# A gated linear-attention layer whose outputs are turned by DMA instead of by TensorE, with three steps reordered

## The diff under test

`turn_o` is gone. ScalarE writes the high half of `og` in token order (`og_hi`), VectorE the low half (`og_lo`), and the sync engine turns each by one DMA transpose into `ot_hi` and `ot_lo`. On VectorE `okn` (the normalised key product) comes ahead of the gating of chunks 0 and 1, and the gating of chunks 2 and 3 moves behind the next pair's first `gate` step. On ScalarE the first softmax chunk comes ahead of the first value copy. On TensorE, in the middle pairs, the projection of s (`nxt[2]`) moves from ahead of `chunk_states` to behind `ok_before`, and the first value projection (`nxt[3]`) from ahead of `turn_ok` to behind it.

```diff
+            def turn_outputs(it):
+                b, p = divmod(it, PAIRS)
...
+                for src, ready, dst, loaded in ((og_hi, og_hi_ready, ot_hi, ot_hi_loaded), (og_lo, og_lo_ready, ot_lo, ot_lo_loaded)):
+                    sp.wait_ge(ready, it + 1)
+                    sp.dma_start(dst[:, 2 * p:2 * p + 2, :].rearrange("p h (c t) -> p (h c) t", t=TOK), src,
+                                 transpose=True).then_inc(loaded, 16)
...
-            def act_keep_o(it, p, split=2):
-
-                act.wait_ge(og_turned, it + 1)
-                act.wait_ge(wo_split, split)
-                nc.scalar.copy(ot_hi[:, bass.ds(p * 2, 2), :], ps[:, 6:8, :]).then_inc(ot_hi_ready, 1)
+            def act_keep_o(it):
+
+                act.wait_ge(og_ready, primed(it + 1))
+                act.wait_ge(ot_hi_loaded, primed(16 * it))
+                nc.scalar.copy(og_hi.rearrange("p (h c d) -> p h c d", h=2, c=NCH),
+                               og.rearrange("p c h d -> p h c d")).then_inc(og_hi_ready, 1)
...
                 if nxt:
                     nxt[2]()
+                    if turn_x or not before:
+                        nxt[3]()
+                act.wait_ge(top_ready, it + 1)
+                act_softmax(j, (0,))
+                if nxt and before and not turn_x:
                     nxt[3]()
-                act.wait_ge(top_ready, it + 1)
-                act_softmax(j, (0, 1))
+                act_softmax(j, (1,))
                 if nxt:
                     nxt[4]()
                 act_softmax(j, (2, 3))
...
-            def keep_o_low(it, p):
-
-                dve.wait_ge(ot_hi_ready, it + 1)
-                nc.vector.tensor_tensor(ot_lo[:, bass.ds(p * 2, 2), :], ps[:, 6:8, :],
-                                        ot_hi[:, bass.ds(p * 2, 2), :], ALU.subtract).then_inc(ot_ready, 1)
+            def keep_o_low(it):
+
+                dve.wait_ge(og_hi_ready, it + 1)
+                dve.wait_ge(ot_lo_loaded, primed(16 * it))
+                nc.vector.tensor_tensor(og_lo.rearrange("p (h c d) -> p h c d", h=2, c=NCH), og.rearrange("p c h d -> p h c d"),
+                                        og_hi.rearrange("p (h c d) -> p h c d", h=2, c=NCH),
+                                        ALU.subtract).then_inc(og_lo_ready, 1)
...
                     sum_key_states(it, j)
-                    if before:
-                        norm_and_gate(it - 1, 1 - j, (0, 1))
 
                 dve.wait_ge(ok_done, it + 1)
                 dve.wait_ge(cinv_ready, primed(it + 1))
                 nc.vector.tensor_tensor(okn, ps[:, turned, :], cinv, ALU.mult).then_inc(okn_ready, 1)
+                if before:
+                    norm_and_gate(it - 1, 1 - j, (0, 1))
                 if turn_x:
-                    norm_and_gate(it - 1, 1 - j, (0, 1))
-                if before:
                     norm_and_gate(it - 1, 1 - j, (2, 3))
...
                 if nxt:
-                    dve.wait_ge(og_ready, primed(it))
+                    dve.wait_ge(og_half_ready, primed(it))
                     nxt[1]()
+                if before and not turn_x:
+                    norm_and_gate(it - 1, 1 - j, (2, 3))
+                if nxt:
                     nxt[0]()
                     running_sum_first(it + 1, 1 - j)
+                    dve.wait_ge(og_ready, primed(it))
                     nxt[2]()
...
-                    nxt[2]()
+                    if not before:
+                        nxt[2]()
                     chunk_states(it, j)
                     ok_within(it, j)
                     ok_before(it, j)
-                if next_b is None:
-                    nxt[3]()
+                    nxt[2 if before else 3]()
 
                 turn_ok(it, j)
-                if next_b is not None:
+                if before:
                     nxt[3]()
                 nxt[4]()
-                if before:
-                    turn_o(it - 1)
                 nxt[5]()
                 turn_pv(it, j)
...
-                pe.wait_ge(ot_ready, primed(it))
+                outputs_loaded(it)
                 pe.wait_ge(wo_split, 2)
-                heads(0, H1 - 4)
-                turn_o(it)
-                heads(H1 - 4, H1 - 2)
-                pe.wait_ge(ot_ready, primed(it + 1))
+                heads(0, H1 - 2)
+                outputs_loaded(it + 1)
                 heads(H1 - 2, H1).then_inc(wo_done, 1)
```

More of the change, by code:

```diff
@@ L165, in build_program @@
         ws_dp = view(C)
+        at[0] = (at[0] + 7) // 8 * 8
+        og_hi, og_lo = (view(NCH * DV).bitcast(f16) for _ in range(2))
         at[0] = 0
@@ L204, in build_program @@
             pv_ready pv_turned pc_ready b_done b_masked o_done ssq1_ready total2_ready var1_ready
-            gain_ready og_ready og_turned ot_hi_ready ot_ready wo_done
+            gain_ready og_half_ready og_ready og_hi_ready og_lo_ready ot_hi_loaded ot_lo_loaded wo_done
             wu_loaded wu_mixed wd_loaded w2_loaded scales_ready wu_done wu_high_ready wu_scaled wd_done wd_copied wd_stage dn_hi_ready x4_staged x4_turned
@@ L222, in build_program @@
          pv_turned, pc_ready, b_done, b_masked, o_done, ssq1_ready, total2_ready, var1_ready, gain_ready,
-         og_ready, og_turned, ot_hi_ready, ot_ready, wo_done, wu_loaded, wu_mixed, wd_loaded, w2_loaded, scales_ready, wu_done, wu_high_ready,
+         og_half_ready, og_ready, og_hi_ready, og_lo_ready, ot_hi_loaded, ot_lo_loaded, wo_done, wu_loaded, wu_mixed, wd_loaded, w2_loaded, scales_ready, wu_done, wu_high_ready,
          wu_scaled, wd_done, wd_copied, wd_stage, dn_hi_ready, x4_staged, x4_turned, xt4_ready, xt4_lo_ready,
@@ L233, in build_program @@
                   cinv_ready, pc_ready, total2_ready, var1_ready, k4t_copied, q4t_copied,
-                  res_ready, b_masked, ot_ready, og_ready)
+                  res_ready, b_masked, og_half_ready, og_ready, ot_hi_loaded, ot_lo_loaded)
         def primed(count):
@@ L335, in _ @@
             sp.dma_start(wo_raw, a["w_out1"]).then_inc(wo_loaded, 16)
+            def turn_outputs(it):
+                b, p = divmod(it, PAIRS)
+                if p == 0 and b:
+                    sp.wait_ge(wo_done, b)
+                if it < 2:
+                    sp.wait_ge(wo_split, it + 1)
+                for src, ready, dst, loaded in ((og_hi, og_hi_ready, ot_hi, ot_hi_loaded), (og_lo, og_lo_ready, ot_lo, ot_lo_loaded)):
+                    sp.wait_ge(ready, it + 1)
+                    sp.dma_start(dst[:, 2 * p:2 * p + 2, :].rearrange("p h (c t) -> p (h c) t", t=TOK), src,
+                                 transpose=True).then_inc(loaded, 16)
             for b in range(1, BATCH):
@@ L340, in _ @@
                              x[:, bass.ds(b, 1)].rearrange("p a c n -> p (a c n)")).then_inc(xs_staged, 16)
+                for p in range(PAIRS):
+                    turn_outputs((b - 1) * PAIRS + p)
             def stage_x4(b):
@@ L354, in _ @@
             last = (BATCH - 1) * PAIRS
+            turn_outputs(last)
+            turn_outputs(last + 1)
             sp.wait_ge(vg_done, (last + 3) * NCH)
@@ L358, in _ @@
                 sp.dma_start(dst, src).then_inc(w2_loaded, 16)
+            for p in range(2, PAIRS - 2):
+                turn_outputs(last + p)
             sp.wait_ge(vg_done, (last + 7) * NCH)
             sp.dma_start(wd_raw, a["w_down"]).then_inc(wd_loaded, 16)
+            for p in range(PAIRS - 2, PAIRS):
+                turn_outputs(last + p)
             for b in range(BATCH - 1):
@@ L626, in act_pair @@
                 if before:
-                    act_keep_o(it - 1, p - 1, 2 - j)
+                    act_keep_o(it - 1)
                 if nxt:
@@ L649, in act_batch @@
                     act_squares1(it + (PAIRS - 1), range(NCH))
-                    act_keep_o(it + (PAIRS - 1), PAIRS - 1)
+                    act_keep_o(it + (PAIRS - 1))
             def act_up_high(i):
@@ L667, in act_last_pair @@
                 act_up_high(3)
-                act_keep_o(it - 1, PAIRS - 2)
+                act_keep_o(it - 1)
                 act_up_high(4)
@@ L673, in act_last_pair @@
                 act_up_high(7)
+                act_keep_o(it)
                 for n in range(4):
@@ L677, in act_last_pair @@
                                    ps[:, n % 2, :]).then_inc(wd_copied, 1)
-                act_keep_o(it, PAIRS - 1)
             first = act_project_steps(0, 0)
@@ L1072, in norm_and_gate @@
                                                               ALU.mult, ALU.mult)
+                    if c == 1:
+                        last.then_inc(og_half_ready, 1)
                 if chunks[-1] == NCH - 1:
                     last.then_inc(og_ready, 1)
-            def keep_o_low(it, p):
-                dve.wait_ge(ot_hi_ready, it + 1)
-                nc.vector.tensor_tensor(ot_lo[:, bass.ds(p * 2, 2), :], ps[:, 6:8, :],
-                                        ot_hi[:, bass.ds(p * 2, 2), :], ALU.subtract).then_inc(ot_ready, 1)
+            def keep_o_low(it):
```

(18 more changed lines are left out.)

## The program it belongs to

```python
z = cumlogsumexp(s, axis=2); g = exp(z_prev - z); p = exp(s - z)
hk = hk * g + k p^T;  ok = q . hk              # first recurrence, over tokens
pv = softmax(ok, axis=-1)
hv = hv * g + p v^T;  o = pv . hv              # second recurrence
o = o * rsqrt(mean(o*o) + EPS) * g_norm_weight
o = o * (g * sigmoid(g))                       # g = x @ Wg
return o.reshape(b, t, 16 * 128) @ Wo
```

## Baseline

| What | Value |
|---|---|
| the profiled execution, its time / its span | 1147.54 us / 1145.7 us |
| PE busy / DVE busy / ACT busy | 1077.9 (94%) / 857.9 (75%) / 610.9 us (53%) |
| PE's granted clock over the span | 0.988 |
| share of the chain that ended last: PE / DVE / ACT / issue | 72% / 15% / 6% / 5% |
| start of the first query projection in two middle pairs, one behind the other | 508.49 and 528.00 us |
| one 512 KB load to landing (L339's queue, xs from x) | 3.2 us |

### One profiled run, no edit

One profiled execution on the slowest core, in us unless ns is written; L12 is line 12 of the kernel. 1 busy time (PEld: TensorE's weight loads), 2 busy tenths in 40 slices (PEclk: granted clock), 3 DMA queues, 4 the chain that ended last, 5 costly groups with the idle time before them and its releaser, 6 DMA issues.

```text
span 1145.7 us, 23699 instructions
## 1 busy us (share of the span) xinstructions
PE 1077.9 (94%) x8760; PEld 684.3 (60%) x8760; DVE 857.9 (75%) x1768; ACT 610.9 (53%) x1868; POOL 103.9 (9%) x67
## 2 busy tenths in 40 slices
PE   6788888978999999999999999999999999999998
PEld 4423233335567677766767866666867666666665
DVE  5985577797888887688888388888478888485445
ACT  4877897875555553255554155555145555333332
POOL 1200000000321001010100001010000103100001
PEclk9899999998999999999999999999999999999999
DMA  5221002010200000000000000000002000000001
GB/s 183 105 69 34 33 1 84 1 65 15 78 2 0 0 1 2 19 2 0 0 0 20 1 1 1 0 0 19 1 1 80 0 30 7 1 19 9 29 37 37
DMA packets 7841, 28.24 MB, mean 25 GB/s; under 512 B 1632, under 2 KB 2656, under 8 KB 6880
## 3 DMA queue, kind: packets, MB, share of 16 engines
q1 hardware_dynamic: 7776, 27.35, 6.6%
HBM read 21.05 MB, written 2.10 MB: 20 GB/s over the span
## 4 chain that ended last, share of the span: by engine, by line
PE 72%; DVE 15%; ACT 6%; issue 5%; POOL 1%; DVEq 0%; POOLq 0%; ACTq 0%
PE ps L1511 12%; PE ps L1496 10%; PE ps L1803 7%; PE ps L1934 6%; PE ps L1754 5%; PE ps L1945 3%; PE ps L1737 3%; PE ps L1406 3%; PE ps L1665 2%; DVE region_b_sb L1100 2%; ACT region_b_sb L483 2%; PE ps L1653 2%; PE ps L1712 2%; PE ps L1748 2%; PE ps L1396 2%
## 5 line engine op out<-in xcount | busy, mean ns | idle before, releaser
L1511 PE MATMUL ps<-region_a_sb 128*128 (+1 forms) x768 | 186.0, 379 | 1.4 <-ACT region_b_sb L558 1.4
L483 ACT ACTIVATE region_b_sb<-ps 128x1024 f32<-128x1024 f32 x128 | 123.1, 1026 | 26.1 <-PE ps L1396 26.1
L1496 PE MATMUL ps<-region_a_sb 128*128 128x512 f16 x564 | 128.0, 379 | 4.4 <-issue 2.8
L564 ACT ACTIVATE region_b_sb<-ps 128x256 f32<-128x256 f32 x128 | 51.9, 406 | 127.2 <-PE ps L1511 127.2
L1511 PEld LDWEIGHTS ps<-region_a_sb 128*128 128x128 f16 x768 | 72.3, 98 | 71.0 <-issue 4.8
L1056 DVE RECIPROCAL region_b_sb<-region_b_sb 128x512 f32<-128x512 f32 x32 | 107.3, 3353 | 1.1
L399 POOL TENSOR_TENSOR region_b_sb<-region_b_sb,half_sb 128x8 f32<-128x8 f32 x32 | 52.4, 1637 | 550.3 <-DVE region_b_sb L1061 550.3
L1496 PEld LDWEIGHTS ps<-region_a_sb 128*128 (+1 forms) x564 | 54.7, 98 | 64.4 <-issue 4.0
L589 ACT ACTIVATE region_a_sb<-ps 128x128 f32<-128x128 f32 x256 | 66.9, 284 | 43.1 <-PE ps L1754 43.1
L600 ACT ACTIVATE region_b_sb<-ps,region_b_sb 128x64 f32<-128x64 f32 x256 | 77.8, 335 | 16.5 <-DVE region_b_sb L1138 14.5
L1803 PE MATMUL ps<-w_out_sb,region_b_sb 128*128 128x256 f16 x768 | 85.8, 273 | 0.0
(11 more groups left out here) (199 smaller groups left out, 2040.0 us busy)
## 6 DMA issues: line engine op xcount, KB each, us to landing
w_out_sb<-in_w_all SPq DMA_DIRECT2D x16, 448.0 KB, 4.0
xs_sb<-x_sb SPq DMA_DIRECT2D x8, 512.0 KB, 3.2
region_b_sb<-in_x_t SPq DMA_DIRECT2D x4, 512.0 KB, 4.2
x_sb<-in_x SPq DMA_DIRECT2D x1, 2048.0 KB, 7.9
region_b_sb<-in_w_ff SPq DMA_DIRECT2D x2, 1024.0 KB, 7.5
region_b_sb<-in_w_out SPq DMA_DIRECT2D x1, 2048.0 KB, 8.9
region_a_sb<-in_w_ug SPq DMA_DIRECT2D x1, 2048.0 KB, 8.0
out_x<-x_sb SPq DMA_DIRECT2D x3, 512.0 KB, 2.7
```

Of the source, the lines that this page charges most:

```text
L483: nc.scalar.activation(probs[:, s % 4], ps[:, 2 * (s % 2):2 * (s % 2) + 2, :], ACT.Exp).then_inc(exp_done, 1)
L1496: last = nc.tensor.matmul(ps[:, bank, :], columns_of(w, k, p, n * 128, 128), xp[:, k, :], start=(i == 0), stop=(i == len(products) - 1))
L1511: last = nc.tensor.matmul(ps[:, c % 2, :], xp[:, k, c * TOK:(c + 1) * TOK], columns_of(w, k, p, QKS, VG), start=(i == 0), stop=(i == len(p ...
```

## Timing with the edit

Run time went up by 0.65%.

The kernel after took 1155.0 us (median of 4 runs, 1154.24 to 1155.78), the kernel before on the same chip 1148.26 us: a ratio of 1.0065, 95% interval 1.0049 to 1.0080. The change cost 6.7 us. The profiled execution of after took 1154.24 us, with a span of 1152.4 us.

The account below looks back on a forecast made before the run. The prediction took TensorE to set a middle pair's pace (19.5 us), VectorE close behind. About plus 22 us in 24 middle pairs and minus 6 us in last pairs and output projection gave plus 16 us, about 1164 us, range 1134 to 1180.

Parts of the forecast that it names:

- this gating: VectorE, middle pair: gating of chunks 2 and 3, 1.11 us, now stands behind the first gate step, ahead of pc.
- Slower, in spite of 28 us of transposes removed: Whole kernel: eight transposes go, 0.87 us of each pair's chain, about 28 us over 32 pairs; slower nevertheless, chance 0.58.
- TensorE's move makes VectorE wait for its first gate step: Middle pair: later first value projection puts VectorE's first gate step at about 10.4 instead of 9.5 us; wait some 1.7 us.
- Plus 0.9 us in each middle pair, 22 us: 24 middle pairs: pc ends at about 15.1 instead of 13.75 us, token transposes start at about 17.8 instead of 16.9.
- VectorE's sum of 17.6 us of 19.5: Middle pair before the change: VectorE's operations add up to about 17.6 us, leaving 1.9 us to spare behind TensorE's 19.5.
- Minus 6 us in the last pairs and output projections: Last pairs of a sequence and output projection: they lose their transposes, 7 times 0.87 us, minus 6 us.
- DMA transposes show 0 to 2 us at the start of each output projection: Four sequences: DMA transposes run beside the pairs, showing only where the output projection starts, 0 to 2 us each.

## Afterwards

### Why the prediction was right in its direction and wrong in its size

The main cause of the slowdown is one place in VectorE's order: the gating of chunks 2 and 3 (1.12 us) behind the next pair's first gate step instead of ahead of it. With that one exchange the kernel took 1147.56 us instead of 1155.0, ratio to before 0.9999 (0.9989 to 1.0008), and the middle pair went from 19.78 to 19.41 us. With only the other gating (chunks 0 and 1) put back it stayed at 1154.42 us. In a middle pair the turning by DMA alone changed nothing (19.50 us), the new orders of TensorE and ScalarE took off 0.09 us (19.41), and VectorE's new order added 0.37 us (19.78). The prediction had named this gating among its costs, and so its direction was more than luck; the size was not right.

- **Slower, in spite of 28 us of transposes removed: right.** That they gain nothing in a middle pair is shown by the turning by DMA alone, with all orders as before: 1150.05 us, with a middle pair of 19.50 us, as before. TensorE's last softmax transpose starts 12.69 us into the pair with and without them; it waits for ScalarE's exponentials. The chain of waits had shown the transposes as its own, since it follows one of two nearly tied ways; the 0.28 us wait of TensorE for the softmax just behind them was the sign of the tie. The prediction booked them as removed from the chain before it weighed the rest.
- **TensorE's move makes VectorE wait for its first gate step: the wait was right, its cost wrong.** Forecast were 10.4 us into the pair and a wait of 1.7 us; measured 10.09 and 1.80 us. But with VectorE's order alone put back the gate step is as late and the pair takes 19.41 us, less than before. The late step costs only because work that could have been done during the wait, the gating of chunks 2 and 3, stands behind it.
- **Plus 0.9 us in each middle pair, 22 us: the step that failed, over three times too large.** Measured were 0.27 us, 6.6 us over 24 pairs. The gate step came 0.3 us earlier than worked out. The way from it to the end of pc (what VectorE writes for TensorE's second products) took 4.28 us (522.96 to 527.24, in a pair that starts at 512.87) where 4.7 us were added up. VectorE's rows along that way add up to 4.63 us: durations of neighbouring rows overlap (the gating is shown from 523.30 for 1.12 us, to 524.42; the next operation starts at 524.34). pc ended at 14.37 instead of the forecast 15.1 us, the token transposes started at 17.16 instead of 17.8. The prediction also followed pc alone. In the trace TensorE's last value projection, which waits for VectorE's second gate step, ended at 527.32, just behind pc (527.24), and the chain of waits runs through it. For the same reason of overlap VectorE's sum of 17.6 us of 19.5 understated what it had to spare: in the pair before that starts at 508.49 us it was busy for 16.59 us.
- **Minus 6 us in the last pairs and output projections: the second term that failed, at least 5 us too much.** These places held eight turns of 0.87 us, where the prediction counted seven. The output projections of the second to fourth sequence did become 0.9 us shorter each, but two of them started 0.3 and 0.6 us later, and that of the first became 1.6 us longer by a wait for a DMA transpose. The last pairs of the first three sequences kept their length (20.80 us against 20.76). The kernel's last pair was 0.67 us shorter, but TensorE's granted clock over it was 1.00 instead of 0.91, so this can't be put down to the turns (last section). All these places together came to minus 0.7 us, that pair included. The two errors have opposite signs: with this term near zero and the first one right, the sum would have been what was measured.
- **DMA transposes show 0 to 2 us at the start of each output projection: nearly right in size, in part at another place.** The sum had no term for it. Against before, the start came 0 to 0.6 us later. In the first sequence a wait of 2.29 us stood ahead of the last two heads, where VectorE does two layer norms ahead of the low half.

### What to carry to other kernels

An operation on the chain of waits is worth its duration only as far as the next chain lies behind it; a short wait of the same engine for another one, just behind the operation, is a sign that it does not. When a producer is made later, look at what its consumer could do during the wait: VectorE, which took its work in program order, made up for its late input only with work placed ahead of that input (idle 0.77 us instead of 1.80), not behind it. Take elapsed time between the starts of rows for a stretch of back-to-back operations, not the sum of their durations.

### What the hardware showed beyond that

The DMA transposes landed fast but took much of the engines. From the DMA part of the page of after:

```profile
q1 hardware_dynamic: 75360, 44.13, 15.0%
...
region_b_sb<-region_b_sb SPq DMA_TRANSPOSE x64, 3.1
```

From the page of before:

```profile
q1 hardware_dynamic: 7776, 27.35, 6.6%
```

A transpose of 256 KB took 3.1 us to landing, against 3.5 us for a plain copy of 512 KB (xs from x). But the 64 of them added 16.78 MB and 8.4% of 16 engines' time to a queue that before had 27.35 MB in 6.6%: 16.78 MB in 97 us (8.4% of 1152.4) are about 173 GB/s of packet time, against about 362 GB/s for the plain transfers of before. The Trainium skill, page "Advanced Engine Details and Errata", section "X-Bar Transpose (TRN2)", has transposing DMAs as fast as regular ones. By the packet time here they were about half as fast. Their packets were all under 512 B, 67,584 more of this size than before; whether the small packets or the transposing made the rate, these runs don't show. The lower rate cost nothing in the middle pairs, which took 19.50 us with and without the DMA transposes.

The other surprise is the wait in the first sequence's output projection. Timeline of after (start us, us, engine, line, operation, out<-in, count, idle before):

```profile
456.64 1.39 DVE L256 BATCH_NORM_STATS2 bn_sb<-x_sb 128x6 f32<-128x256 f32 x4
...
461.07 1.40 DVE L256 BATCH_NORM_STATS2 bn_sb<-x_sb 128x6 f32<-128x256 f32 x4
...
465.52 1.22 DVE L1109 TENSOR_TENSOR region_b_sb<-region_a_sb,region_b_sb 128x1024 f16<-128x1024 f32 x1
...
470.04 2.78 PE L1830 MATMUL ps<-w_out_sb,region_b_sb 128*128 128x256 f16 x24 [2.29 <-DMA region_b_sb<-region_b_sb]
```

The two layer norms (their first operation is L256) stand between the last gating and the low half (L1109), and TensorE waits for the transpose of that half. The same row with the outputs turned by DMA alone and all orders as before:

```profile
466.57 4.03 PE L1825 MATMUL ps<-w_out_sb,region_b_sb 128*128 128x256 f16 x24 [2.29 <-DMA region_b_sb<-region_b_sb]
```

The busy times of one stretch, of after and then of the turning alone (the columns are the stretch, its length, PE, PEld, DVE, ACT and POOL busy with their instructions, then the granted clock, the DMA share and GB/s):

```profile
462.00:475.00 13.00, 10.71 (x88) 8.34 (x87) 5.64 (x17) 0.60 (x1) 1.01 (x1) 1.00 0.21 61
...
462.00:475.00 13.00, 10.71 (x68) 7.22 (x67) 4.44 (x13) 1.95 (x4) 1.00 (x1) 0.87 0.21 61
```

The same 24 products took 2.78 us in one and 4.03 us in the other, behind the same wait of 2.29 us. The granted clock had a mean of 0.87 in that stretch, so TensorE spent part of it at the lower of its two levels, 1.2 instead of 2.4 GHz; in after it was 1.00 there. Of the seven kernels that turn by DMA, three took 4.0 to 4.3 us for these products in their profiled execution and four took 2.78, each behind a wait of 2.3 us. What decides between them, these runs don't show. With the turning alone the way from the last pair of the first sequence to the first of the second took 45.60 us, against 42.35 before.

The length of the kernel's last pair goes with the clock too. TensorE stands idle there for up to 2.7 us at a time. By one profiled execution of each kernel:

| Granted clock over the last pair | Its length, us | Kernels |
|---|---|---|
| 1.00 | 18.83 to 18.87 | after; the gating of chunks 2 and 3 ahead of the gate step; TensorE's order put back |
| 0.91 | 19.44 to 19.54 | before; VectorE's order put back; the gating of chunks 0 and 1 put back |
| 0.84 | 21.53 to 21.58 | turned by DMA alone; only the projection of s put back |

At the clock of 0.91 the kernel before, which still has its eight transposes there, took 19.54 us, and two kernels without them took 19.44 and 19.48. So this pair, too, gained at most 0.1 us from their removal; the rest of the 0.67 us between before and after goes with the clock. Its 16 second products show the same: 1.16 us in after, 2.08 us with the turning alone.
